# Vision tower on one core: the layer-norm rows are written on GpSimd instead of ScalarE, and the order of steps is new

**Trace summary.** The page is one execution under the profiler, slowest core; times in us unless marked ns, Lnnn a source line. Parts: engine busy times, 40 slices in busy tenths (PEclk is TensorE's granted clock), DMA queues, the critical chain, the costliest instruction groups (busy, mean ns, idle before and its releaser), DMA issues.

```text
span 4737.7 us, 143681 instructions
## 1 busy us (share of the span) xinstructions
PE 4070.7 (86%) x46284; PEld 3170.4 (67%) x46284; DVE 3444.2 (73%) x12355; ACT 3609.8 (76%) x7665; POOL 2718.3 (57%) x6289
## 2 busy tenths in 40 slices
PE   4689998998998998998998999899899988749995
PEld 3566666666666666666666666666666666539994
DVE  3478887887887887887887888788788887534445
ACT  2588888888898988888888888888888887522221
POOL 3346666665665665665666566666666665435553
PEclk7799999999999999999999999999999999759997
DMA  5011111222211121122222122111212220017778
GB/s 99 1 13 28 26 22 24 27 27 28 27 27 26 27 27 21 23 27 28 27 27 28 26 27 28 27 24 23 26 27 27 27 27 6 5 30 216 229 213 274
DMA packets 242398, 222.38 MB, mean 47 GB/s; under 512 B 26717, under 2 KB 212640, under 8 KB 241408
## 3 DMA queue, kind: packets, MB, share of 16 engines
q1 hardware_dynamic: 215408, 172.71, 20.5%
q0 software_dynamic: 19200, 26.42, 1.8%
q10 hardware_dynamic: 7056, 14.13, 1.0%
HBM read 172.66 MB, written 41.60 MB: 45 GB/s over the span
## 4 chain that ended last, share of the span: by engine, by line
POOL 42%; issue 36%; PE 11%; ACT 4%; DVE 3%; POOLq 2%; DMA 1%; SPq 0%; DVEq 0%; ACTq 0%
POOL rstd L1052 10%; POOL h L1091 6%; POOL sorted_x L1138 4%; POOL token_y L1194 3%; POOL ve L1047 3%; POOL mroot L1057 2%; POOL work L1080 2%; PE psum L689 2%; POOL nbias L1062 2%; POOLq L199 2%; POOL prob L1122 2%; PE psum L577 2%; PE psum L650 2%; DVE neg_max L1279 1%; PE psum L674 1%
## 5 line engine op out<-in xcount | busy, mean ns | idle before, releaser
L1279 DVE TENSOR_REDUCE neg_max<-psum 69x4 fp32r<-69x788 f32 (+2 forms) x1280 | 1149.4, 935 | 292.0 <-PE psum L650 283.2
L906 ACT ACTIVATE prob<-psum 128x788 f32<-128x788 f32 (+2 forms) x1280 | 923.9, 780 | 126.4 <-PE psum L674 111.7
L674 PE MATMUL psum<-qk 32*128 32x197 f32 (+2 forms) x10240 | 587.2, 345 | 150.1 <-ACT prob L906 54.3
L650 PE MATMUL psum<-qk 32*128 32x197 f32 (+1 forms) x10240 | 608.9, 353 | 85.7 <-ACT prob L906 43.9
L863 ACT ACTIVATE yn<-h,nbias,rstd 128x128 f32<-128x128 f32 (+1 forms) x1280 | 553.1, 488 | 119.0 <-POOL nbias L1062 118.4
L1052 POOL TENSOR_TENSOR rstd<-ve,mhalf 128x2 f32<-128x2 f32 x832 | 581.8, 699 | 60.3
L674 PEld LDWEIGHTS psum<-qk 32*128 32x128 f32 (+1 forms) x10240 | 382.1, 166 | 304.9 <-issue 102.8
L650 PEld LDWEIGHTS psum<-qk 32*128 32x128 f32 (+1 forms) x10240 | 385.5, 166 | 229.7 <-ACT prob L906 98.2
L689 PE MATMUL psum<-prob,vpad 128*32 128x197 f32 (+2 forms) x10240 | 509.5, 343 | 9.3 <-POOL prob L1122 4.4
L1047 POOL TENSOR_TENSOR ve<-mv,eps 128x2 f32<-128x2 f32 x704 | 136.5, 194 | 630.0 <-DVE mv L1264 623.0
L1314 DVE TENSOR_TENSOR h<-psum,h 128x128 f32<-128x128 f32 (+1 forms) x1024 | 246.4, 282 | 307.7 <-PE psum L577 217.9
(11 more groups left out here) (221 smaller groups left out, 8966.5 us busy)
## 6 DMA issues: line engine op xcount, KB each, us to landing
prob<-w SPq DMA_DIRECT2D x221, 256.0 KB, 3.2
prob<-x SPq DMA_DIRECT2D x192, 196.0 KB, 6.1
prob<-x SPq DMA_DIRECT2D x192, 189.0 KB, 7.2
prob<-sorted_x SPq DMA_DIRECT2D x112, 132.0 KB
prob<-token_y SPq DMA_DIRECT2D x32, 394.0 KB, 14.3
prob<-kept ACTq DMA_DIRECT2D x12, 394.0 KB
out<-prob ACTq DMA_DIRECT2D x12, 394.0 KB, 6.1
kept<-h SPq DMA_DIRECT2D x64, 64.0 KB
```

The source lines that it names most:

```text
L650: last = mm(strip_bank(name, l, j)[0:m, 1 - a, 0:n], qk[s][strip, 0, a, t0:t0 + m], qk[s][strip, 1, a, 0:n], start=(l != ROPE), stop=(l != ...
L674: last = mm(strip_bank(name, l, j)[0:m, a, first:NTOK], qk[s][strip, 1, a, t0:t0 + m], qk[s][strip, 0, a, first:NTOK], start=True, stop=True)
L906: run(prob_of(s, t)[0:m, 4 * half:4 * half + 4, first:NTOK], heads_in(f"scores{t}", l, half)[0:m, :, first:NTOK], ACT.Exp, scale=SCALE).th ...
L1279: v.tensor_reduce(neg_max[s][0:m, t, first:first + 2 * STRIP].rearrange("p (j a x) -> p j a x", a=2, x=HD)[:, :, :, 0], heads_in(f"rows{t} ...
```

**Starting point.**

| what | value |
|---|---|
| median of 3 runs | 4741.31 us (4736.17 to 4741.4) |
| profiled execution, its own time | 4739.9 us |
| its span in the trace | 4737.7 us |
| busy: PE (TensorE) | 4070.7 us, 86% |
| busy: ACT (ScalarE) | 3609.8 us, 76% |
| busy: DVE (VectorE) | 3444.2 us, 73% |
| busy: POOL (GpSimd) | 2718.3 us, 57% |

**Computes.**

```python
def layernorm(x, w, b):                       # two for each of 4 layers, and the final one
    mu = jnp.mean(x, axis=-1, keepdims=True)
    var = jnp.mean(jnp.square(x - mu), axis=-1, keepdims=True)
    return (x - mu) * jax.lax.rsqrt(var + EPS) * w + b

for i in range(DEPTH):
    y = layernorm(h, ln1_w[i], ln1_b[i])
    ...                                       # attention
    y = layernorm(h, ln2_w[i], ln2_b[i])
    ...                                       # MLP
h = layernorm(h, norm_w, norm_b)
h = h + attn(_layernorm(h))                   # retrieval
h = h + ffn(_layernorm(h))                    # rmsnorm, rotary attention, rmsnorm, experts
```

**Modification.** The step `norm` and its six relatives leave ScalarE's list and enter GpSimd's. GpSimd's steps `mroot` and `nbias` (mean times root, and its negative) are gone: the new `norm` subtracts the mean and multiplies by the root in one instruction per block of rows, after a one-column instruction on `carrier`. Who waited for ScalarE's `norm` now waits for GpSimd's. All four orders and TensorE's assignment of PSUM banks are new.

```diff
-TOWER_S = ("norm", "yT", "q_keep", "k_keep", "v_keep", "exp00", "exp01", "exp10", "exp11", "parts", "norm2", "yT2",
+TOWER_S = ("yT", "q_keep", "k_keep", "v_keep", "exp00", "exp01", "exp10", "exp11", "parts", "yT2",
            "gelu")
-TOWER_G = ("rstd", "root", "mroot", "nbias", "bias", "normalise", "rstd2", "root2", "mroot2", "nbias2", "bias2")
+TOWER_G = ("rstd", "root", "norm", "bias", "normalise", "rstd2", "root2", "norm2", "bias2")
...
-SCALAR_ORDER = ("4433514332125503201040041042355355123540000224034235445333145111004041334")
-GPSIMD_ORDER = ("012111022225540200004444034222233331355444444544443333555200000444403445")
...
+SCALAR_ORDER = ("445343335253012104000411332555252005420403404113351135100433")
+GPSIMD_ORDER = ("002150225142140004434333222304444455444333555550444300024441051")
...
                 def turn(l, s, b, name, norm, read):
-                    lap.wait(scalar_done[s], SCALAR, (norm, l), b)
+                    lap.wait(gpsimd_done[s], GPSIMD, (norm, l), b)
...
-                def norm(l, s, b, ready, src, dst, rms=False):
-
-                    lap.wait(gpsimd_done[s], GPSIMD, (ready, l), b)
-                    for t, (_, m) in enumerate(TILES):
-                        if rms:
-                            last = run(dst[s][0:m, t, 0:D], src[s][0:m, t, :], ACT.Identity,
-                                       scale=rstd[s][0:m, t:t + 1])
-                        else:
-                            last = run(dst[s][0:m, t, 0:D], src[s][0:m, t, :], ACT.Identity,
-                                       scale=rstd[s][0:m, t:t + 1], bias=nbias[s][0:m, t:t + 1])
-                    last.then_inc(scalar_done[s], 1)
...
-                def mean_root(s, b, root):
-                    lap.wait(gpsimd_done[s], GPSIMD, root, b)
-                    nc.gpsimd.tensor_tensor(mroot[s][:, :], mv[s][:, :, 0], rstd[s][:, :],
-                                            ALU.mult).then_inc(gpsimd_done[s], 1)
-
-                def negate(s, b, product):
-                    lap.wait(gpsimd_done[s], GPSIMD, product, b)
-                    nc.gpsimd.tensor_tensor(nbias[s][:, :], zero2[:, :], mroot[s][:, :],
-                                            ALU.subtract).then_inc(gpsimd_done[s], 1)
+                def norm(l, s, b, root, src, dst, rms=False):
+
+                    lap.wait(gpsimd_done[s], GPSIMD, (root, l), b)
+                    nc.gpsimd.tensor_tensor(carrier[:, 56 + s:57 + s], mhalf[:, 0:1], mhalf[:, 0:1], ALU.mult)
+                    for t, (_, m) in enumerate(TILES):
+                        to, at = dst[s][0:m, t, 0:D], src[s][0:m, t, :]
+                        if rms:
+                            last = nc.gpsimd.tensor_scalar(to, at, rstd[s][0:m, t:t + 1], None, ALU.mult)
+                        else:
+                            last = nc.gpsimd.tensor_scalar(to, at, mv[s][0:m, t, 0:1], rstd[s][0:m, t:t + 1],
+                                                           ALU.subtract, ALU.mult)
+                    last.then_inc(gpsimd_done[s], 1)
...
                 def add_row(l, s, b, norm, col):
-                    lap.wait(scalar_done[s], SCALAR, norm, b)
+                    lap.wait(gpsimd_done[s], GPSIMD, norm, b)
```

More of the change, by code:

```diff
@@ L135 @@
           "gate2", "place_in", "rows_of", "dest_f", "dest")
[L136 to L140, removed]
+ROPE_S = ("ret_yT", "ret_qk_keep", "ret_v_keep", "ret_oT", "rms1_yT",
+          "v_keep", "q_keep", "k_keep", "exp00", "exp01", "exp10", "exp11", "parts", "rms2_yT", "second")
+ROPE_G = ("final_rstd", "final_root", "final_norm", "final_scale", "final_shift", "ret_rstd",
+          "ret_root", "ret_norm", "x_rstd", "x_root", "x_norm", "rms1_rstd", "rms1_root", "rms1_norm",
+          "sum_q", "sum_k", "cut0", "cut1", "normalise", "sum_up", "rms2_rstd", "rms2_root", "rms2_norm", "scatter")
 def steps_of(first, tower, rest):
@@ L153 @@
 GPSIMD = steps_of(("pack0", "pack1", "number"), TOWER_G, ROPE_G)
-TENSOR_ORDER = ("355524310234025150200135400405430512315030221502243144353453140145330032130423")
-VECTOR_ORDER = ("312552224440440403535355223253300004404115533544315155502201045555550550505454543333454543"
-                "221010")
-SCALAR_ORDER = ("4433514332125503201040041042355355123540000224034235445333145111004041334")
-GPSIMD_ORDER = ("012111022225540200004444034222233331355444444544443333555200000444403445")
-TENSOR_BANKS = ("0 4 7 7 4 1 42 64 7 24 60 2 2 0 3 6 1 6 6 3 46 46 2 46 04 2 7 3 7 2 2 2 3 3 60 06 3 02 24 6 5 6 0 7 "
-                "4 7 1 2 06 24 5 40 64 6 1 0 0 7 5 5 3 3 3 2 2 7 4 5 02 40 7 02 04 1 0 0 0 3")
+TENSOR_ORDER = ("552343023405121502403001540143132505202310524044314054143325051331305034230324")
+VECTOR_ORDER = ("515222444044040353535523332520041144000434113355514555050404242505055054543553545353551532"
+                "210120")
+SCALAR_ORDER = ("445343335253012104000411332555252005420403404113351135100433")
+GPSIMD_ORDER = ("002150225142140004434333222304444455444333555550444300024441051")
+TENSOR_BANKS = ("2 1 3 3 2 5 42 26 7 20 60 7 3 3 0 6 6 0 6 7 46 46 4 24 04 2 2 5 1 1 3 4 3 5 46 64 2 46 40 7 4 1 2 2 "
+                "5 3 1 3 60 64 3 20 46 3 0 0 1 0 3 3 2 6 1 6 1 3 0 1 42 46 0 04 20 4 3 2 2 1")
 BANKS = {step: [int(n) for n in banks] for step, banks in zip(TENSOR, TENSOR_BANKS.split())}
@@ L246, in build @@
         eps2 = sb("eps2", [P, 2])
-        zero2 = sb("zero2", [P, 2])
         carrier = sb("carrier", [P, 64])
@@ L292, in build @@
         rstd = per_slot("rstd", [P, 2])
-        mroot = per_slot("mroot", [P, 2])
-        nbias = per_slot("nbias", [P, 2])
         logit = per_slot("logit", [P, 2, EXPERTS])
@@ L945, in walk @@
                     "start": start, "parts": parts,
[L946 to L952, removed]
                     "yT": lambda l, s, b: to_yT(l, s, b, "turn", column(l, L_LN1), column(l, L_LN1 + 1)),
@@ L1007, in _ @@
             for s in SLOTS:
-                for a in (h, hh, yn, yT, stats, mv, ve, mroot, gap, picked, either, logit, den, second, topf, gate, top,
+                for a in (h, hh, yn, yT, stats, mv, ve, gap, picked, either, logit, den, second, topf, gate, top,
                           rstd, work):
@@ L1017, in _ @@
             nc.gpsimd.memset(eps2[:, :], EPS)
-            nc.gpsimd.memset(zero2[:, :], 0.0)
             nc.gpsimd.iota(expert_i[:, :], pattern=[[1, EXPERTS]], base=0, channel_multiplier=0)
@@ L1095, in final_scale @@
                 def final_scale(l, s, b):
-                    lap.wait(scalar_done[s], SCALAR, ("final_norm", l), b)
+                    lap.wait(gpsimd_done[s], GPSIMD, ("final_norm", l), b)
                     for t, (_, m) in enumerate(TILES):
@@ L1146, in walk @@
                     "root": lambda l, s, b: root(s, b, ("rstd", l)),
-                    "mroot": lambda l, s, b: mean_root(s, b, ("root", l)),
-                    "nbias": lambda l, s, b: negate(s, b, ("mroot", l)),
+                    "norm": lambda l, s, b: norm(l, s, b, "root", h, yn),
                     "bias": lambda l, s, b: add_row(l, s, b, ("norm", l), L_BP),
@@ L1151, in walk @@
                     "root2": lambda l, s, b: root(s, b, ("rstd2", l)),
-                    "mroot2": lambda l, s, b: mean_root(s, b, ("root2", l)),
-                    "nbias2": lambda l, s, b: negate(s, b, ("mroot2", l)),
+                    "norm2": lambda l, s, b: norm(l, s, b, "root2", h, yn),
                     "bias2": lambda l, s, b: add_row(l, s, b, ("norm2", l), L_B2),
@@ L1156, in walk @@
                     "final_root": lambda l, s, b: root(s, b, ("final_rstd", l)),
-                    "final_mroot": lambda l, s, b: mean_root(s, b, ("final_root", l)),
-                    "final_nbias": lambda l, s, b: negate(s, b, ("final_mroot", l)),
+                    "final_norm": lambda l, s, b: norm(l, s, b, "final_root", h, yn),
                     "final_scale": final_scale, "final_shift": final_shift,
@@ L1161, in walk @@
                     "ret_root": lambda l, s, b: root(s, b, ("ret_rstd", l)),
-                    "ret_mroot": lambda l, s, b: mean_root(s, b, ("ret_root", l)),
-                    "ret_nbias": lambda l, s, b: negate(s, b, ("ret_mroot", l)),
+                    "ret_norm": lambda l, s, b: norm(l, s, b, "ret_root", h, yn),
                     "x_rstd": lambda l, s, b: invert(s, b, ("x_moments", l)),
                     "x_root": lambda l, s, b: root(s, b, ("x_rstd", l)),
-                    "x_mroot": lambda l, s, b: mean_root(s, b, ("x_root", l)),
-                    "x_nbias": lambda l, s, b: negate(s, b, ("x_mroot", l)),
+                    "x_norm": lambda l, s, b: norm(l, s, b, "x_root", h, hh),
                     "rms1_rstd": lambda l, s, b: invert(s, b, ("rms1_square", l), True),
                     "rms1_root": lambda l, s, b: root(s, b, ("rms1_rstd", l)),
+                    "rms1_norm": lambda l, s, b: norm(l, s, b, "rms1_root", hh, yn, True),
                     "rms2_rstd": lambda l, s, b: invert(s, b, ("rms2_square", l), True),
```

(3 more changed lines are left out.)

**After the run.** The edit cost 6.4% of the run time.

| | us |
|---|---|
| after, median of 4 runs | 5046.18 (5039.22 to 5051.26) |
| before, median of 4 runs | 4741.35 (4736.17 to 4746.19) |
| ratio | 1.0642 (95% interval 1.0624 to 1.0661) |

A forecast was written before the change was run, and what follows sets the result against it. No engine was taken as full: the 61.43 us period was TensorE's work plus 6.3 us waiting, with ScalarE hardly catching up. Winning back 2.4 us over 64 images gives 154 us; 4741 − 154 is about 4587 us, between 4430 and 4770.

The forecast's parts named there:

- the term of 26 row instructions: On GpSimd, per image: the 26 new instructions over the rows, priced like the row add at 0.43 us, cost 11.2 us.
- The rest of its bill: GpSimd per image: 38.0 us, minus 4.3 for 22 tiny instructions lost, plus 2.5 for 13 tiny ones gained.
- the norm's own chain changes little: In the norm's chain: two tiny instructions and a crossing to ScalarE go, one tiny instruction comes; no time given.
- The rival that the prediction named: New form costs 0.9 us: GpSimd fullest at 59.6 us, period about 64 us, about 4900 us; slower had chance 0.22.
- the waiting of today: In the tower: 6.3 us per image in which TensorE waits for its neighbours, within the 61.43 us period.
- A second term: In the tower: with ScalarE well clear, the new order wins back about 2.4 of TensorE's 6.3 us waiting per image.
- nearly as busy as TensorE: In the tower: ScalarE, 53.8 us per image against TensorE's 55.1, is the one that can hardly catch up.
- The relief itself: On ScalarE: 22 instructions of 0.49 us and 4 of 0.40 us leave, 12.4 us per image, leaving about 41.4 us.
- the sign: Whole kernel: predicted faster, with chances 0.71 faster, 0.07 the same and 0.22 slower.

**Why the prediction was wrong.**

The prediction said about 4587 us, 154 us faster; the kernel takes 5046.18 us, 305 us slower (ratio 1.0642, 1.0624 to 1.0661).

**The main cause of the slowdown is the price of the new row instruction on GpSimd.** A subtract and a multiply with two numbers per row take 0.79 to 0.80 us for 128 columns, the multiply alone 0.60 us. With these 26 instructions per image replaced by a multiply of the rows by a constant table, which leaves the norm out and takes 0.455 us, and nothing else changed, the same kernel took 4683.73 us, 362 us less. With the norm moved but the orders of before, the same replacement took 396 us off (5153.5 to 4757.18 us), so the price makes the loss under either set of orders.

**The step that failed: the term of 26 row instructions, 11.2 us.** The prediction had no row of the new form and took that of the row add, 0.43 us, as the nearest. It measured 22 x 0.795 + 4 x 0.605 = 19.9 us. GpSimd came to 55.6 us per image, not 47.4. The rest of its bill was right: the tiny instruction measured 0.195 us, put at 0.196. The claim that the norm's own chain changes little failed with it: ahead of its turns of the normed rows TensorE idled 4.1 us in 2000 before, 156.5 us after, and 5.3 us with the cheap multiply.

**The rival that the prediction named came true in its cause, not in its mechanism.** It was that the new form costs 0.9 us, which would make GpSimd the fullest engine at 59.6 us and, with the waiting of today, give a period of about 64 us and 4900 us. That sum does not come out: 59.6 + 6.3 us of waiting is 65.9 us, and 64 x 4.5 us more than 4741 is about 5030 us. That this lies near the 5046 us measured is luck, for GpSimd did not become the fullest engine. At 0.795 us GpSimd was still just below TensorE (55.6 against 56.7 us), and the period was already 66.5 us. So GpSimd, which works its list in order with others waiting on it, slowed the ring of engines before it was full. With 7.6 us per image of GpSimd work put behind the norms, on a result that nobody reads, the cheap kernel rose from 4683.73 to 4903.22 us. Each microsecond of that load cost about 0.45 us per image (3.4 of 7.6), although GpSimd had been idle for a quarter of the time (75% busy from 1000 to 3000 us).

**A second term was too large: that a ScalarE set free would let TensorE win back 2.4 us per image.** With nearly the assumed price, 0.455 us, the changed kernel gained 55 us, 0.9 us per image, not 154; with the orders of before it gained nothing (4757.18 us, one run). In the kernel before, with its orders kept, narrower norms that took 2.4 us per image from ScalarE's busy time gave 49 us, and taking 5.6 us gave 76 us. So ScalarE did hold the period a little, but the first microseconds counted most; "nearly as busy as TensorE" was read as "holds TensorE up". In the trace of the kernel before, TensorE stood idle 209 us in 2000; the trace puts 59 us of that down to ScalarE as the last to release it, 1.8 us per image, and 116 us to VectorE.

**The relief itself was too large as well.** The 12.4 us taken off ScalarE added up durations of instructions that overlap. With the norm moved and the old orders kept, ScalarE's busy time fell from 3609.8 to 3027.6 us, 9.1 us per image. This did not turn the sign.

**What the new orders did.** They helped. With the norm moved and the old orders kept, the kernel took 5153.5 us (1.0878 of before, 1.0855 to 1.0901), 107 us more than with the new ones. They also group ScalarE's steps so that it loads its function tables less often: in 2000 us the two groups of loads before count 193 (97 and 96), after 118, which is about 6 and 4 per image. How much of the 107 us that gives was not tried.

**What stays open.** How much of the 362 us comes from the rows' lateness alone was not measured; 143 us (362 - 219) is a difference of two kernels whose loads are not quite equal (8.1 and 7.6 us by durations, 9.0 and 7.1 us by GpSimd's busy time). TensorE's mean granted clock was also lower in the kernel after (0.922 to 0.927 over its runs, 0.937 to 0.947 before); how much of the 305 us that makes is not known, but with the old orders the price cost its 396 us at 0.935 to 0.942 against 0.942, so the loss does not need it. No attempt was made to give GpSimd a correct norm in a cheaper form.

**What to carry to other kernels.**

A form that has no row in the trace has no price: the sum should be done with the nearest row and again with twice that, and if the sign changes between the two, the forecast is about that price and its chances should say so. Here, rows with a number per row were dearer on GpSimd than rows with rows, so a move to GpSimd is first tried with one such instruction. Durations of instructions that overlap are not added up; what an engine gains is read from its busy time. And in a ring of engines that work in order, idle time is not free room: here load on an engine at 75% cost almost half its length, while relief of one at 88% was worth less with each microsecond.

**What the runs showed of the hardware.**

- GpSimd, 128 columns of 32-bit floats: two tables 0.43 us (add) and 0.455 us (multiply); one number per row 0.60 us; two numbers per row, two operations, 0.79 to 0.80 us. 69 rows cost what 128 rows cost (790 and 798 ns). The power on 2 columns takes 0.69 to 0.71 us, almost as much as a norm of 128 columns.
- ScalarE: scale and bias on 8 columns take 390 ns, on 128 columns 491 ns, so a sixteenth of the columns still costs four fifths of the time. Such instructions overlap in the trace of the kernel before: two in a row take 0.87 us, four 1.64 us.
- A load of ScalarE's function tables takes 1283 ns in these traces, before and after. The Trainium skill, page "ScalarE: Activation LUTs", section "What ACT_TABLE_LOAD costs", gives about 1283 ns for the load, and the trace agrees; the drain that the page adds was not looked for here.
- The mean granted clock of TensorE over a run (1 is full speed) was 0.937 to 0.947 before, 0.935 to 0.942 with the norm moved and the old orders, and 0.941 to 0.944 with the cheap multiply under the new orders (0.922 in the profiled run), but 0.922 to 0.927 in the kernel after and 0.925 to 0.933 with the cheap multiply and the added load. So it was lower where the new orders met a loaded GpSimd, not with the new orders as such, although TensorE was busier in the kernel after than with the old orders (853 against 824 us of the stretch from 2000 to 3000 us). What lowers it was not tried.
